# New instruction orders for all five engines and a sixth ring place for split weights in a gated cross-attention and mixture-of-experts block

## What was changed

`WRING` goes from 5 to 6 places and `STAGING` from 10 to 9 buffers; to make room, `shared_part` and `combine_t` have no memory of their own any more and lie in the two halves of `v_flat`, the flattened values of pairs 0 and 1. All five orders are new. On TensorE, `project:0` now stands ahead of `queries:2`, `weigh:0` ahead of `gate_up:0`, and the extra matmuls behind `project:1` grow from 12 to 17. The expression for the hidden buffers of the last ten steps gives the same numbers as before (2 * 12 is a multiple of 8). The diff leaves out the later lines of three orders.

```diff
--- before.py
+++ after.py
@@ -27,7 +27,7 @@
 QUARTERS = 4
 TOKENS = PAIRS * PAIR
 COMBINE = EXPERTS + 1
-STAGING = 10
+STAGING = 9
 UNITS = 8
 QUAD = 4
 QUADS = EXPERTS // QUAD
@@ -38,7 +38,7 @@
 
 
 ONCE = SHARED_CHUNKS + QUAD
-RESIDENT, WRING = ONCE, 5
+RESIDENT, WRING = ONCE, 6
 FIRST, BOTH = ONCE, CHUNKS - ONCE
 
 STEPS = [(c, (0,)) for c in range(ONCE)] + [(c, (0, 1)) for c in range(ONCE, CHUNKS)] + \
@@ -58,54 +58,55 @@
 
 ORDER = {
     "PE":
-        "keys:0 queries:0 score:0 queries:1 keys:1 score:1 turn0:0 turn1:0 value0:0 value1:0 turn0:1 turn1:1 "
-        "value0:1 value1:1 queries:2 project:0 score:2 route:0 project:1 gate_up:0 weigh:0 route:1 gate_up:1 "
-        "gate_up:2 weigh:1 turn0:2 turn1:2 value0:2 value1:2 queries:3 gate_up:3 down:0 score:3 down:1 "
-        "project:2 gate_up:4 route:2 down:2 gate_up:5 gate_up:6 weigh:2 turn0:3 down:3 turn1:3 value0:3 "
-        "value1:3 gate_up:7 gate_up:8 gate_up:9 project:3 down:4 down:5 route:3 gate_up:10 down:6 down:7 "
-        "weigh:3 down:8 down:9 gate_up:11 gate_up:12 gate_up:13 gate_up:14 down:10 down:11 down:12 gate_up:15 "
-        "gate_up:16 gate_up:17 down:13 down:14 down:15 gate_up:18 down:16 down:17 gate_up:19 gate_up:20 "
-        "gate_up:21 gate_up:22 gate_up:23 down:18 gate_up:24 down:19 down:20 down:21 gate_up:25 down:22 "
-        "down:23 gate_up:26 gate_up:27 gate_up:28 down:24 gate_up:29 gate_up:30 down:25 gate_up:31 down:26 "
-        "down:27 down:28 down:29 down:30 down:31",
+        "keys:0 queries:0 score:0 keys:1 queries:1 score:1 turn0:0 turn1:0 value0:0 value1:0 turn0:1 turn1:1 "
+        "value0:1 value1:1 project:0 queries:2 route:0 score:2 project:1 weigh:0 gate_up:0 route:1 gate_up:1 "
+        "gate_up:2 weigh:1 turn0:2 turn1:2 queries:3 value0:2 value1:2 gate_up:3 gate_up:4 down:0 score:3 "
+        "down:1 project:2 down:2 down:3 route:2 gate_up:5 gate_up:6 weigh:2 turn0:3 turn1:3 value0:3 value1:3 "
+        "gate_up:7 gate_up:8 gate_up:9 project:3 down:4 down:5 route:3 gate_up:10 down:6 down:7 weigh:3 "
+        "down:8 gate_up:11 gate_up:12 gate_up:13 down:9 gate_up:14 gate_up:15 down:10 down:11 down:12 down:13 "
+        "gate_up:16 gate_up:17 gate_up:18 down:14 down:15 down:16 gate_up:19 gate_up:20 gate_up:21 down:17 "
+        "gate_up:22 gate_up:23 down:18 down:19 down:20 gate_up:24 down:21 gate_up:25 down:22 gate_up:26 "
+        "gate_up:27 gate_up:28 down:23 gate_up:29 gate_up:30 down:24 down:25 gate_up:31 down:26 down:27 "
+        "down:28 down:29 down:30 down:31",
     "SP":
-        "load_keys:2 load_values:2 load_values:3 weights:4 weights:5 load_keys:3 weights:6 weights:7 "
-        "weights:8 combine:0 weights:9 weights:10 spread:0 spread:1 weights:11 weights:12 weights:13 "
-        "weights:14 weights:15 weights:16 weights:17 weights:18 combine:1 spread:2 spread:3 spread:4 spread:5 "
-        "weights:19 spread:6 weights:20 weights:21 spread:7 y:0 y:1",
+        "load_keys:2 load_values:2 weights:4 weights:5 weights:6 load_keys:3 weights:7 weights:8 weights:9 "
+        "combine:0 load_values:3 spread:0 weights:10 weights:11 weights:12 weights:13 weights:14 weights:15 "
+        "weights:16 spread:1 weights:17 combine:1 spread:2 weights:18 spread:3 spread:4 weights:19 weights:20 "
+        "weights:21 spread:5 spread:6 spread:7 y:0 y:1",
     "Pool":
-        "pack:0 root1:1 shift0:0 shift1:0 shift0:1 pack:1 shift1:1 root1:2 root2:0 root1:3 root2:1 weights:0 "
-        "weights:1 pack:2 shift1:2 shift0:2 weights:2 weights:3 pack:3 weights:4 weights:5 root2:2 weights:6 "
...
+        "root1:1 shift0:0 shift1:0 pack:0 shift0:1 shift1:1 pack:1 root2:0 root1:2 root1:3 root2:1 pack:2 "
+        "weights:0 weights:1 shift0:2 shift1:2 weights:2 weights:3 weights:4 weights:5 weights:6 root2:2 "
...
     "ACT":
-        "flatten:0 keys:0 query_copy:0 flatten:1 query_copy:1 keys:1 exp0:0 gates:0 weights:0 exp1:0 "
-        "turned0:0 turned1:0 exp0:1 exp1:1 turned0:1 turned1:1 center1:2 weights:1 center2:0 query_copy:2 "
-        "hidden_in:0 center2:1 weights:2 hidden_in:1 route_exp:0 weights:3 weights:4 divide:0 center1:3 "
-        "weigh:0 weights:5 exp1:2 route_exp:1 exp0:2 tanh:0 tanh:1 divide:1 tanh:2 weigh:1 turned0:2 "
...
+        "flatten:0 keys:0 query_copy:0 flatten:1 gates:0 keys:1 query_copy:1 exp0:0 weights:0 exp1:0 "
+        "turned0:0 weights:1 turned1:0 exp0:1 exp1:1 turned0:1 turned1:1 weights:2 center2:0 hidden_in:0 "
+        "center1:2 query_copy:2 center2:1 route_exp:0 hidden_in:1 weights:3 divide:0 weights:4 weigh:0 "
+        "center1:3 weights:5 exp0:2 tanh:0 route_exp:1 exp1:2 divide:1 tanh:1 tanh:2 weigh:1 hi:0 turned0:2 "
...
     "DVE":
-        "norm1:0 center1:0 norm1:1 keys:0 center1:1 mask0:0 mask1:0 mask0:1 mask1:1 norm1:2 norm1:3 scale0:0 "
-        "scale1:0 center1:2 residual:0 scale0:1 scale1:1 center2:0 residual:1 weights:1 center1:3 hidden_in:0 "
-        "gates:0 center2:1 mask1:2 choose:0 hidden_in:1 combine:0 mask0:2 weights:2 choose:1 weights:4 "
...
+        "norm1:0 center1:0 keys:0 norm1:1 mask0:0 center1:1 mask1:0 mask0:1 mask1:1 scale0:0 norm1:2 scale1:0 "
+        "gates:0 residual:0 norm1:3 center2:0 scale0:1 scale1:1 center1:2 center1:3 residual:1 hidden_in:0 "
+        "weights:1 center2:1 choose:0 mask0:2 combine:0 hidden_in:1 mask1:2 weights:2 choose:1 weights:4 "
...
+        "sums:3",
 }
 
 
@@ -120,7 +121,7 @@
 
 
 WARM = {"start": 9, "keys": (0, 4), "queries": (2, 0), "score": (0, 1), "turn1": (0, 1), "value1": (0, 5),
-        "turn0": (3, 2), "project": (5, 12)}
+        "turn0": (3, 2), "project": (5, 17)}
 
 
 def done(n, p=GROUP_PAIRS - 1):
@@ -155,7 +156,7 @@
         k = n - FIRST
         return (2 * k % 6, (2 * k + 1) % 6), (2 * k) % UNITS
     k = n - FIRST - BOTH
-    return (k % 5,), k % UNITS
+    return (k % 5,), (2 * BOTH + k) % UNITS
 
 
 def units(n):
@@ -267,8 +268,9 @@
         v_block = sb("v_block", [128, 2, 2, HEADS // 2, VTHIN])
         inv_sum = sb("inv_sum", [128, HEADS])
         v_flat = sb("v_flat", [128, len(MADE_KEYS), 2, KC, 128])
+
+        shared_part = v_flat[:, 0:1, :, :, :].rearrange("p o b k c -> p (o b) (k c)")
         attended = sb("attended", [128, D])
-        shared_part = sb("shared_part", [128, GROUP_PAIRS, D])
         x2_norm = sb("x2_norm", [128, D])
         x2t = sb("x2t", [128, KC, PAIR])
 
@@ -284,7 +286,7 @@
         sums = sb("sums", [128, 2])
         inv_sums = sb("inv_sums", [128, 2])
         combine = sb("combine", [128, PAIRS, EXPERTS])
-        combine_t = sb("combine_t", [EXPERTS, PAIRS, PAIR])
+        combine_t = v_flat[0:EXPERTS, 1:2, :, :, :].rearrange("p o b k c -> p (o b k) c")
 
 
         x2t_hi = sb("x2t_hi", [128, KC, TOKENS], f32r)
```

## The computation

```python
def _layernorm(x, eps=1e-05): ...            # no scale, no shift
def attention(q, k, v):                      # 16 heads of 16, causal mask, softmax(q k / 4) v

def ffn(x):                                  # x: (4096, 256)
    probs = softmax(x @ w_router)            # 16 experts, the best 4 kept and renormalised
    g, u = einsum('th,ehf->tef', x, w_gate), einsum('th,ehf->tef', x, w_up)      # F = 128
    moe = einsum('tef,efh->th', silu(g) * u * combine[:, :, None], w_down)
    shared = (silu(x @ w_sh_gate) * (x @ w_sh_up)) @ w_sh_down                   # 704 wide
    return moe + sigmoid(x @ w_sh_expert_gate) * shared

x = x + tanh(g_xattn) * attention(_layernorm(x), ctx, ctx)      # x, ctx: (64, 64, 256)
x = x + tanh(g_ffn) * ffn(_layernorm(x))
```

## The kernel as it stood

| | |
|---|---|
| time, median of 3 runs | 137.46 us (136.82 to 137.93) |
| profiled execution, its own time | 138.16 us |
| its span on the slowest core (core 0) | 136.5 us (8 cores: 132.8 to 136.5) |
| PE busy | 127.3 us, 93% |
| PEld (weight loads) busy | 108.8 us, 80% |
| DVE busy | 99.4 us, 73% |
| ACT busy | 69.1 us, 51% |
| POOL busy | 67.6 us, 50% |
| chain that ended last | PE 64%, DVE 13%, DMA 9%, issue 4%, POOL 4%, ACT 3% |
| DMA | 16.05 MB, mean 118 GB/s |

### Profiler output for the unedited kernel

One profiled execution on the slowest core, in us unless ns is written; L12 is line 12 of the kernel. 1 busy time (PEld: TensorE's weight loads), 2 busy tenths in 40 slices (PEclk: granted clock), 3 DMA queues, 4 the chain that ended last, 5 costly groups with the idle time before them and its releaser, 6 DMA issues.

```text
span 136.5 us, 2682 instructions; the slowest of 8 cores (132.8 to 136.5 us)
## 1 busy us (share of the span) xinstructions
PE 127.3 (93%) x942; PEld 108.8 (80%) x944; DVE 99.4 (73%) x253; ACT 69.1 (51%) x152; POOL 67.6 (50%) x82
## 2 busy tenths in 40 slices
PE   6977989889999999999999999999999999999992
PEld 2444656779788889889888878898988999999991
DVE  2477998959588999879355497998739546576693
ACT  4348587865776764893124653356413252314430
POOL 4436745979139922540049987449257553420000
PEclk9999999856999999999999999999999999999998
DMA  4899677910074998000058804996300000020002
GB/s 104 227 304 236 152 243 178 289 44 2 8 248 169 388 321 323 16 2 9 20 135 110 197 5 91 167 180 234 140 0 0 0 2 0 5 79 0 0 0 77
DMA packets 7789, 16.05 MB, mean 118 GB/s; under 512 B 1152, under 2 KB 3424, under 8 KB 7776
## 3 DMA queue, kind: packets, MB, share of 16 engines
q1 hardware_dynamic: 7488, 15.34, 41.0%
q10 hardware_dynamic: 288, 0.54, 1.2%
HBM read 15.32 MB, written 0.56 MB: 116 GB/s over the span
## 4 chain that ended last, share of the span: by engine, by line
PE 64%; DVE 13%; DMA 9%; issue 4%; POOL 4%; ACT 3%; SPq 0%; DVEq 0%; POOLq 0%; ACTq 0%
PE ffn_ps L1037 12%; PE ffn_ps L1038 11%; PE ffn_ps L1039 11%; PE att_ps L1037 7%; PE att_ps L1039 7%; PE att_ps L1038 7%; DMA resid<-in_x 4%; DMA spread<-combine_rows 3%; DVE scores L854 3%; PE att_ps L1076 2%; DMA combine_rows<-combine_t 2%; POOL act L587 2%; POOL wd_lo L595 2%; PE att_ps L1104 1%; ACT k_block L656 1%
## 5 line engine op out<-in xcount | busy, mean ns | idle before, releaser
L587 POOL TENSOR_TENSOR act<-act,spread 128x512 f32<-128x512 f32 (+1 forms) x20 | 23.1, 1162 | 28.3 <-DVE act L957 17.8
L1037 PE MATMUL ffn_ps<-x2t_hi,w_hi 128*128 128x256 f32 (+1 forms) x86 | 28.6, 332 | 0.7 <-DVE x2t_lo L899 0.6
L1038 PE MATMUL ffn_ps<-x2t_lo,w_hi 128*128 128x256 f32 (+1 forms) x86 | 28.0, 325 | 0.0
L1039 PE MATMUL ffn_ps<-x2t_hi,wgu_lo 128*128 128x256 f32 (+1 forms) x86 | 27.9, 325 | 0.0
L421 DVE TENSOR_TENSOR h_lo<-act,h_hi 128x512 fp32r<-128x512 f32 (+1 forms) x20 | 16.0, 814 | 10.3 <-ACT h_hi L768 10.3
L768 ACT ACTIVATE h_hi<-act 128x512 fp32r<-128x512 f32 (+2 forms) x22 | 11.1, 524 | 20.4 <-POOL act L587 19.4
L595 POOL TENSOR_TENSOR wd_lo<-raw,w_hi 128x256 fp32r<-128x256 f32 (+1 forms) x22 | 19.0, 880 | 0.0
L1037 PEld LDWEIGHTS ffn_ps<-x2t_hi,w_hi 128*128 128x128 f32 x86 | 17.2, 200 | 2.2 <-issue 1.2
L733 ACT ACTIVATE w_hi<-raw 128x768 fp32r<-128x768 f32 x21 | 17.1, 840 | 2.6 <-PE att_ps L1039 2.6
L757 ACT ACTIVATE act<-ffn_ps 128x256 f32<-128x256 f32 (+2 forms) x24 | 10.8, 450 | 14.9 <-PE ffn_ps L1039 9.8
L1039 PEld LDWEIGHTS ffn_ps<-x2t_hi,wgu_lo 128*128 128x128 f32 x86 | 17.3, 201 | 1.0
(11 more groups left out here) (147 smaller groups left out, 275.2 us busy)
## 6 DMA issues: line engine op xcount, KB each, us to landing
raw<-in_weights SPq DMA_DIRECT2D x21, 384.0 KB, 7.8
spread<-combine_rows SPq DMA_DIRECT2D x7, 512.0 KB, 7.9
k_block<-in_keys SPq DMA_DIRECT2D x8, 128.0 KB, 4.3
v_raw<-in_values ACTq DMA_DIRECT2D x2, 264.0 KB, 4.5
v_raw<-in_values SPq DMA_DIRECT2D x2, 264.0 KB, 4.2
resid<-in_x SPq DMA_DIRECT2D x4, 128.0 KB, 7.0
spread<-combine_rows SPq DMA_DIRECT2D x2, 256.0 KB, 4.2
out<-resid SPq DMA_DIRECT2D x4, 128.0 KB, 1.7
```

What stands on the lines that cost most here:

```text
L587: nc.gpsimd.tensor_tensor(values, values, weight, ALU.mult).then_inc(weighted, 1)
L1037: nc.tensor.matmul(out_ap, a_hi, b_hi, start=first, stop=False, skip_group_check=True)
L1038: nc.tensor.matmul(out_ap, a_hi, b_lo, start=False, stop=False, skip_group_check=True)
L1039: return nc.tensor.matmul(out_ap, a_lo, b_hi, start=False, stop=last, skip_group_check=True)
```

## Expected

The prediction took TensorE to bound the kernel, busy without a gap from 90 to 131 us. Its sum: 137.46 - 0.3 (wait) - 0.7 (clock) - 0.1 (ring) + 0.1 (warming matmuls) is 136.5 us, between 135.0 and 138.3 us.

## Timing with the edit

Change in run time: -0.9%.

The kernel after takes 137.02 us, the kernel before 137.93 us (medians of 20 runs each); the ratio is 0.991 (95% interval 0.988 to 0.994). Ratios and counts of core spans leave out the executions that one die's lower clock slowed or that lie over 1.5% above the fastest of their kernel: 4 of the 20 after, none of the 20 before. The profiled execution took 136.96 us, its slowest core (core 1) 135.2 us.

A forecast was written before the change was run, and what follows sets the result against it.

The forecast's parts named there:

- the gain from the new place of `weigh:0`: Between 20 and 40 us, a gate_up fills TensorE's 0.45 us wait for the routing of pair 0; 0.3 us gained.
- the ring's part: Chunks 15 to 21: the sixth place lets their split start one `down` step earlier; 0.1 us gained in the sum.
- the clock's part: Around 28 to 32 us: warming matmuls and fewer gaps make falls rarer; 1.6 us at under half chance, about 0.7 us.
- at most 0.3 us on the path: From 80 to 131 us: the sixth ring place removes waits off engines TensorE hardly waits for; at most 0.3 us gained.
- nine buffers and the overlays cost nothing: One staging buffer fewer delays only loads with slack, about 0 us; the two overlaid buffers add no visible wait.
- The way feared for the other side: At pair 0, `weigh:0` holds up `gate_up:0` by 0.5 to 1 us, more cores' clocks fall, 1.6 us more: 139.2 us.
- The forecast's measure: Whole span: core 7 kept clock 1.000, ending at 134.9 against core 0's 136.5 us; without falls the slowest gains 1.6 us.

## Looking back

### Why the prediction was right on the time and wrong on its source

The forecast was 136.5 us (135.0 to 138.3), 1.0 us less than the 137.46 us known then, and most likely within 1%. Measured were 137.02 against 137.93 us, 0.9 us less, ratio 0.991. That the total fits is luck in part: the largest gain (0.83 us in the mean of the cores) was left out, and so was a loss of 1.2 us, half of it given back by an earlier start; the gain from the new place of `weigh:0` was set too low by a factor of four, the ring's part is nothing, and the clock's part cannot be told from the runs.

**Main cause.** The kernel became faster because the steps behind the last transpose of combine (`weigh:3`, some 60 us in) now tolerate spread rows that land late. Spread rows are the routing weights, stored to DRAM and loaded back to all partitions; GpSimd multiplies (weighs) the hidden values by them, and its first weighing of 512 tokens waits for them. Their delay is counted from that transpose to this weighing. In the kernel before TensorE idled 0.16 to 1.26 us between 70 and 90 us on seven of eight cores, growing with the delay of the rows beyond some 7.4 us; in the kernel after it idled at most 0.03 us at delays up to 8.50 us, and the stretch from that transpose to the end fell from 74.11 to 73.28 us in the mean. With a single edit in the old kernel (GpSimd makes the rests of down weights 10, 11 and 12 while it waits for the rows, not between two weighings) the kernel took 0.989 (0.984 to 0.995) of the time before; the whole change gives 0.991 (0.988 to 0.994).

That 0.989 rests on three executions (0.992 with two more that ran at 137.9 us), but the trace agrees: the stretch took 73.39 us in the mean and the idle time was gone, on a core whose rows were 8.83 us late too. The other half of the proof is that the new orders up to that transpose alone, with the extra matmuls, gave only 0.998 (0.994 to 1.001). So the edit is enough in the old kernel. In the new one it isn't needed: with only that edit undone the ratio is 0.989 (0.984 to 0.993), as the other engines' orders behind that point differ too. Which of them takes its place was not tried. The likeliest is TensorE's: `gate_up:15` now stands ahead of `down:10`, and so TensorE reaches `down:12`, where it had waited, 18.6 us behind the transpose (core 5 after) and not 15.4 us (core 6 before).

**The step that failed: "at most 0.3 us on the path" behind 60 us.** The forecast held that behind 60 us waits could give back 0.3 us at most. It was read from the slowest core between 80 and 90 us, which idled 0.13 us. The same core idled 0.35 us more between 70 and 80 us, and other cores up to 1.26 us; they were not looked at. The true size is 0.83 us in the mean of the cores and up to 1.6 us for the worst one (75.03 us before, at most 73.47 us after). The forecast also tied the term to the ring: with the sixth place, nine staging buffers and the overlaid buffers alone the ratio is 1.002 (0.998 to 1.005), so the part that the ring was given (0.1 us) is zero within the interval, and that nine buffers and the overlays cost nothing is right to the same accuracy. The ring's use is indirect: with five places chunk 15 would have to wait for `down:10`, and the new order of TensorE could not run.

**weigh:0 ahead of gate_up:0: right direction, wrong size.** The transpose of pair 0's combine moves ahead of the first gate_up, so that the copy behind it no longer holds up the next route matmuls; 0.3 us were counted for that. With only this step put back in the new kernel the stretch from the first score to the last transpose of combine took 54.06 instead of 52.81 us on an ordinary core, 1.25 us more, and the time went from 0.991 to 1.001 of the time before. The wait of the route matmuls (0.45 us) is only the first effect; TensorE then waits 0.44 us more for the routing of the next pair. The way feared for the other side (the transpose holds up gate_up by 0.5 to 1 us, the clock falls on more cores, 139.2 us) did not happen: the first gate_up starts 19.6 us behind the first score with the transpose ahead of it or behind. Its 139.2 us is also not the sum of its parts, since 137.46 + 0.5 to 1 + 1.6 is 139.6 to 140.1.

**What was missing: the new first half costs 1.2 us where the clock doesn't fall.** From the first score to the last transpose of combine an ordinary core took 51.6 us before and 52.8 us after, in spite of that gain. Part of it is that TensorE idles 4.3 instead of 3.5 us there; the five extra matmuls are part of the rest, though by themselves they made this stretch only 0.1 us longer. The clearest gap stands between 20 and 24 us. The kernel before, core 3, and the kernel after, core 0 (length of the stretch, then busy us and instructions of PE, PEld, DVE, ACT, POOL, granted clock, DMA share, GB/s):

```profile
20.00:24.00 4.00, 3.90 (x38) 2.82 (x37) 3.59 (x12) 2.94 (x7) 2.57 (x4) 1.00 0.86 196
```

```profile
20.00:24.00 4.00, 3.20 (x32) 2.26 (x31) 3.32 (x16) 2.45 (x7) 2.05 (x3) 1.00 0.96 247
```

TensorE stands 0.7 us longer there; the queries of pair 2 wait 0.7 us for ScalarE's x_norm, which comes later in the new order. An earlier first score, on which the forecast had no term either, gives half or more of the 1.2 us back: it is 0.58 us earlier in these two profiles, and 0.84 us in the mean of four profiles with the new first half (7.52 us) and four with the old (8.36 us).

**The clock: right that it falls less, only partly right on why, and its worth stays open.** The forecast gave 0.7 us to rarer falls of the clock, by five more extra matmuls (their results are not read) and fewer gaps ahead of the place where it fell. Core spans with a mean granted clock under 0.99 went from 64 of 232 to 5 of 128 (11 of 160 over all 20 executions). Five more extra matmuls alone leave 20 of 96 and a ratio of 0.998 (0.995 to 1.002), though of the means under 0.98 only 3 of 96, where 25 of 232 were; the new first half with them leaves 2 of 72 under 0.99. So the order of the first half does most of it; which step was not found, and it is not the place of `weigh:0` (4 of 96 with that put back). In the kernel before a core under 0.99 ends at 135.8 us in the median, another at 134.05 us. A quarter of the cores (28% less 4%) times 1.7 us is 0.4 us in the mean of the cores (an estimate). For the slowest core, which sets the time, it can be more: before, that core was one under 0.99 in 25 of 29 executions, after in 3 of 16. No run has the rarer falls without the dearer first half; together they gave 0.998 (0.994 to 1.001). The forecast's measure, core 7 of the kernel before as a core that did not fall (134.9 us), was late for other reasons: it had the latest first score of all (8.93 us) and idled 0.70 us between 70 and 90 us, while two cores that did not fall ended at 132.8 us.

**Why the slowest core still isn't at the level of the others.** In the kernel after the median core span is 133.6 us and the median slowest one 135.2 us. In its profile the slow one is core 1, with a granted clock printed as 1.00 throughout. It was slow at the very start. The PE timelines of core 1 and then core 0 at the first score:

```profile
6.26 1.09 PE L1047 MATMUL att_ps<-ident,v_flat 128*128 128x128 f32 x4 [0.98 <-ACT v_flat L647]
7.14 0.64 PE L1056 MATMUL att_ps<-ident,x_norm 128*128 128x128 f32 x2
7.57 1.06 PE L1217 MATMUL att_ps<-zeros 128*128 128x512 bf16 x2
8.56 1.78 PE L1078 MATMUL att_ps<-k_block,q_t 64*64 64x256 f32 x16
```

```profile
5.50 0.63 PE L1047 MATMUL att_ps<-ident,v_flat 128*128 128x128 f32 x4 [0.57 <-ACT v_flat L647]
6.21 0.44 PE L1056 MATMUL att_ps<-ident,x_norm 128*128 128x128 f32 x2
6.49 0.59 PE L1217 MATMUL att_ps<-zeros 128*128 128x512 bf16 x2
7.19 1.11 PE L1078 MATMUL att_ps<-k_block,q_t 64*64 64x256 f32 x16
```

The values landed 0.8 us later, and the same matmuls then took 1.4 to 1.8 times as long, so that the next keys started 2.04 us later (10.27 against 8.23 us) and the core ended 1.9 us later. This is common: in the eight profiles of all kernels the 16 score matmuls took 1.37 to 2.00 us on 17 of 64 cores (11 of 32 with the old first half, 6 of 32 with the new) and 1.11 us on the others. The keys started at 5.8 us or later on 14 of the 17, and on 4 of the other 47. In all four profiles with the new first half the slowest core is one of them. Only 6 of the 17 have a mean granted clock under 0.99, so the counts above miss such cores. No run changes the landing of the values, so that it is the cause is not shown.

### What to carry to other kernels

When an engine waits for a load whose landing varies, put its other work into that wait and not behind it. Judge a stage by all cores: a gap of 0.16 us on one core was 1.26 us on another, and the slowest core sets the time. Plot idle time against the delay of the load; the point where it leaves zero is the slack, and an edit is judged by how far it moves that point. A large reorder can hold one edit that gains and several that cancel each other; halves of it, joined at a point that both orders share, show which. A part that gains nothing alone, as the sixth ring place here, can still be what another part needs.

### What the runs showed of the hardware

- The store of 16 KB to DRAM took 3.23 us until the loads behind it could go, and the load of spread rows 4.69 us, on core 6 of the kernel before; from the transpose to the first use it was 5.3 to 8.9 us over the cores of all profiles. Over those 64 cores the store landed 1.42 to 1.47 us behind its issue on 16, and 2.2 to 3.7 us on the others. The Trainium skill, "DMA: Bandwidth & Descriptors", section "Anatomy of one DMA — SWDGE (gpsimd) path", puts some 2 us of fixed cost on a transfer, for transfers that GpSimd issues, and most of it on the receipt of the write, heaviest for HBM. These stores are issued by SyncE; they agree with a fixed cost of that size, below the figure on 16 cores and above it on 48.
- A rest of down weights (128x256, GpSimd) took 0.74 us at 75.3 us in the kernel before, where VectorE stood idle, and 1.18 us at 72 us (2.35 us for two), where VectorE ran h_lo, with two operands in SBUF, at the same time. GpSimd's edit moved three of them to 57 us (2.50 us for three), and there VectorE paid: its two h_lo of 128x256 took 1.73 us together, against 0.75 us in the kernel before. TensorE waited for nothing in that stretch. So the edit did not end the clash, it moved it to where it cost nothing. The Trainium skill, "SBUF — State Buffer", section "Who interferes with whom", says that a VectorE instruction with two SBUF inputs contends with a GpSimd instruction that reads SBUF, and that the order of issue decides which of them is blocked. The trace agrees, in both directions; no run isolates it.
- A granted clock of 1.00 in the windows doesn't prove full speed at the very start: in the kernel after 16 score matmuls took 1.78 us on core 1 and 1.11 us on core 0, both under a printed 1.00. The first clock entry of the trace stands at 9.99 us on core 1 and at 4.43 us on core 0, and the time ahead of it is printed as 1.00. Of the 17 cores of all profiles with slow scores, 11 have their first entry at 9.46 us or later (the other cores at 7.27 us or earlier), and on 6 a fall to 0.50 is recorded between 8.2 and 10.3 us. The Trainium skill, "TensorE: Matmul & The Clock Gate", section "Seeing it yourself", warns that recorded clock events have been seen to be unreliable on trn2. Here they agree with the durations; it is the stretch ahead of the first one for which the durations alone tell the speed.
